# Three pairwise attention phases as planned streams, joined to the rotary attention phase

### What does this kernel compute?

```python
def _L0_gnn_ref(h, adj, W, a):            # L2 and L3 alike
    Wh = einsum('bni,io->bno', h, W)
    s1, s2 = Wh @ a1, Wh @ a2
    e = leaky_relu(s1[:, :, None] + s2[:, None, :], 0.2)
    e = where(adj > 0, e, NEG_BIG)
    return einsum('bij,bjo->bio', softmax(e, axis=-1), Wh)
...
x = x + _L0_gnn_ref(_layernorm(x), adj, ...)   # phase 0, pairwise
x = x + _L0_ffn_ref(_layernorm(x), ...)        # phase 1
x = x + _L1_gnn_ref(_layernorm(x), ...)        # phase 2
x = x + _L1_ffn_ref(_layernorm(x), ...)        # phase 3
x = x + _L2_gnn_ref(_layernorm(x), adj, ...)   # phase 4, pairwise
x = x + _L2_ffn_ref(_layernorm(x), ...)        # phase 5
x = x + _L3_gnn_ref(_layernorm(x), adj, ...)   # phase 6, pairwise
x = x + _L3_ffn_ref(_layernorm(x), ...)        # phase 7 rotary attention and routing, then the experts
```

### Which lines change?

The pairwise phases 0, 4 and 6 get a plan in place of the old table. Their PSUM banks are divided by purpose rather than by buffer set, with one bank each for the transposed input, the projection and the result, and two each for scores and transposed weights. The normalisation moves from VectorE to ScalarE (with a small shift computed on VectorE), and the reciprocal becomes a stage of its own. In the joining of phases, the stages of a planned phase that lie ahead of its first transpose are sorted among the last stages of the phase before it; the layer-norm statistics of a group wait only for that group's update in the phase before.

```diff
-SHIFTED = (5,)
+PLANNED = (0, 4, 5, 6, 7)
+SHIFTED = (0, 4, 5, 6)
...
         def ln_stats(dve, k, i, g):
-            if first(i):
+            if k in PLANNED and k:
+                dve.wait_ge(sem["x_new"], x_phase_done(k - 1) + g + 1)
+                dve.wait_ge(sem["ln_moments"], upto(k, i, g) - NG)
+            elif first(i):
                 dve.wait_ge(sem["x_new"], x_before(k, i, g))
...
+        GAT_XNT, GAT_WH, GAT_OUT = PS[0][0], PS[0][1], PS[1][2]
+        GAT_S, GAT_PT = PS[0][2:4], PS[1][0:2]
...
-            def project(pe, i, g):
-                all_free(pe, k, i, g)
+            def xnT(pe, i, g):
+                if first(i) and g == 0:
+                    pe.wait_ge(sem["x_new"], x_phase_done(k))
+                pe.wait_ge(sem["xn_ready"], upto(k, i, g))
+                if g or not first(i):
+                    pe.wait_ge(sem["xnt_ready"], upto(k, i, g) - 1)
+                for e in range(GRAPHS):
+                    ins = pe_.transpose(slot(GAT_XNT, e), xn[g][:, e, :], s("ident"))
+                ins.then_inc(sem["xnt_psum"], 1)
+
+            def proj(pe, i, g):
                 pe.wait_ge(sem["xnt_ready"], upto(k, i, g))
...
-            return [lambda act, i, g: xnt_copy(act, k, i, g), leak, copy_wh, exps]
+            return {"xcp": xcp, "wh": wh, "leak": leak, "ex": ex, "apply": lambda a, i, g: ln_scale(a, k, i, g)}
...
-        GAT_WAY = "D1.0 D.3 P.5 D.6 T.5 A.7 T.5 T1.0 A.7 A.3 D.9 A1.3 T.5 D.6 T.5 D.8"
+        GAT_PLAN = ("stats:0.00 mom:2.43 shift:6.01 xnT:7.03 apply:9.89 score:10.08 xcp:12.36 proj:14.02 rstd:15.21 "
+                    "leak:17.19 wh:17.59 mx:18.19 ex:23.23 pT:23.25 rec:24.01 ptc:27.90 agg:28.36 upd:34.83 ")
+        GAT_EVERY = 7.24
...
-                emit([(at - 2 * whole, *rest) for at, *rest in left] + turn_of(0))
+                ready = times["xnT"] if letter in "DAP" else 0.0
+                emit([(at, *rest) for at, *rest in left] + [(at - ready, *rest) for at, *rest in turn_of(0)])
...
-                ends = [((t - ITER - parts) + at / whole, g, stage, i) for t in range(ITER, ITER + parts - 1)
+                end = (ITER - 1) * whole + (NG - 1) * whole / NG + max(times.values())
+                return [(t * whole + at - end - 1.0, g, stage, i) for t in range(ITER, ITER + parts - 1)
                         for at, g, stage, i in turn_of(t)]
```

More of the change, by code:

```diff
@@ L262, in ln_moments @@
             dve.wait_ge(sem["ln_stats"], upto(k, i, g))
-            if k in SHIFTED and not first(i):
+            if k in SHIFTED and not (k == 0 and first(i)):
                 dve.wait_ge(sem["xn_ready"], upto(k, i, g) - NG)
@@ L297, in ln_scale @@
             act.wait_ge(sem["ln_shift"], upto(SHIFTED.index(k), i, g))
-            if not first(i):
+            if k or not first(i):
                 act.wait_ge(sem["xnt_psum"], upto(k, i, g) - NG)
@@ L306, in xn_transpose @@
             before = g + 1 - NG
-            if k in (3, 6) and first(i):
+            if k in (1, 3) and first(i):
                 pe.wait_ge(sem["x_new"], x_phase_done(k))
-            elif k in (1, 7) or first(i):
+            elif k == 1 or first(i):
                 pe.wait_ge(sem["x_new"], x_before(k, i, g))
@@ L338, in project @@
                 pe.wait_ge(sem["xnt_ready"], upto(k, i, g))
+                if g or not first(i):
+                    pe.wait_ge(sem["gat_wh"], nth_group(i, g, 1, 0 + l * GROUPS))
                 for e in range(GRAPHS):
-                    ins = pe_.matmul(PS[g][1][:, e * N:(e + 1) * N], xnt[g][:, e * N:(e + 1) * N], s(f"gat{l}_w"),
-                                     start=True, stop=True)
+                    ins = pe_.matmul(slot(GAT_WH, e), slot(xnt[g], e), s(f"gat{l}_w"), start=True, stop=True)
@@ L342, in project @@
                 ins.then_inc(sem["gat_proj"], 1)
-            def scores(pe, i, g):
-                pe_.matmul(PS[g][2][:, :], score_w[:, l, 1, :], xnt[g][:, :], start=True, stop=False)
-                for e in range(GRAPHS):
[L348 to L351, removed]
@@ L353, in transpose, with score @@
-            def transpose(pe, i, g):
-                pe.wait_ge(sem["gat_exp"], upto(l, i, g))
+            def score(pe, i, g):
+                pe.wait_ge(sem["xnt_ready"], upto(k, i, g))
+                if not first(i):
+                    pe.wait_ge(sem["gat_max"], nth_group(i, g, 1, -1 + l * GROUPS))
+                pe_.matmul(GAT_S[g][:, :], score_w[:, l, 1, :], xnt[g][:, :], start=True, stop=False)
+                for e in range(GRAPHS):
+                    pe_.matmul(slot(GAT_S[g], e), slot(xnt[g], e), score_w[:, l, 0, :], start=False, stop=False)
+                pe_.matmul(GAT_S[g][:, :], ident_bf[:, :], maskgroup(i, g), start=False, stop=True).then_inc(sem["gat_score"], 1)
@@ L355, in transpose, with pT, agg @@
+            def pT(pe, i, g):
+                pe.wait_ge(sem["gat_exp"], nth_group(i, g, 1, 1 + l * GROUPS))
                 for e in range(GRAPHS):
-                    ins = pe_.transpose(PS[g][0][:, e * N:(e + 1) * N], A[g][:, e * N:(e + 1) * N], s("ident"))
+                    ins = pe_.transpose(slot(GAT_PT[g], e), slot(A[g], e), s("ident"))
                 ins.then_inc(sem["gat_pt"], 1)
-            def aggregate(pe, i, g):
-                pe.wait_ge(sem["gat_ptc"], upto(l, i, g))
-                pe.wait_ge(sem["gat_wh"], upto(l, i, g))
+            def agg(pe, i, g):
+                pe.wait_ge(sem["gat_ptc"], nth_group(i, g, 1, 1 + l * GROUPS))
+                pe.wait_ge(sem["gat_wh"], nth_group(i, g, 1, 1 + l * GROUPS))
+                if g or not first(i):
+                    pe.wait_ge(sem["x_new"], x_before(k, i, g) + 1)
@@ L362, in aggregate @@
                 for e in range(GRAPHS):
-                    ins = pe_.matmul(PS[g][3][:, e * N:(e + 1) * N], Bb[g][:, e * N:(e + 1) * N],
-                                     Cc[g][:, e * N:(e + 1) * N], start=True, stop=True)
+                    ins = pe_.matmul(slot(GAT_OUT, e), slot(Bb[g], e), slot(Cc[g], e), start=True, stop=True)
                 ins.then_inc(sem["gat_agg"], 1)
-            return [lambda pe, i, g: xn_transpose(pe, k, i, g), project, scores, transpose, aggregate]
+            return {"xnT": xnT, "proj": proj, "score": score, "pT": pT, "agg": agg}
@@ L369, in gat_act, with xcp @@
         def gat_act(k, l):
-            def leak(act, i, g):
[L371 to L379, removed]
+            def xcp(act, i, g):
+                act.wait_ge(sem["xnt_psum"], upto(k, i, g))
+                if not first(i):
+                    act.wait_ge(sem["gat_proj"], nth_group(i, g, 1, -1 + l * GROUPS))
+                if not first(i):
+                    act.wait_ge(sem["gat_score"], nth_group(i, g, 1, -1 + l * GROUPS))
+                act_.activation(xnt[g][:, :], GAT_XNT[:, :], ACT.Copy).then_inc(sem["xnt_ready"], 1)
@@ new lines, in wh @@
+            def wh(act, i, g):
+                act.wait_ge(sem["gat_proj"], nth_group(i, g, 1, 1 + l * GROUPS))
+                if not first(i):
+                    act.wait_ge(sem["gat_agg"], nth_group(i, g, 1, -1 + l * GROUPS))
+                act_.activation(Cc[g][:, 0:W], GAT_WH[:, :], ACT.Copy).then_inc(sem["gat_wh"], 1)
+            def leak(act, i, g):
+                act.wait_ge(sem["gat_score"], nth_group(i, g, 1, 1 + l * GROUPS))
+                act_.activation(Cc[g][:, W:2 * W], GAT_S[g][:, :], ACT.Relu, scale=-0.8).then_inc(sem["gat_leak"], 1)
@@ L380, in exps, with ex @@
+            def ex(act, i, g):
+                act.wait_ge(sem["gat_max"], nth_group(i, g, 1, 1 + l * GROUPS))
+                if not first(i):
+                    act.wait_ge(sem["gat_inv"], nth_group(i, g, 1, -1 + l * GROUPS))
                 for e in range(GRAPHS):
-                    ins = act_.activation(A[g][:, e * N:(e + 1) * N], Bb[g][:, e * N:(e + 1) * N], ACT.Exp,
-                                          bias=row[:, g, e:e + 1], scale=-1.0, accum_out=tot[:, g, e:e + 1])
+                    ins = act_.activation(slot(A[g], e), slot(Bb[g], e), ACT.Exp, bias=row[:, g, e:e + 1], scale=-1.0,
+                                          accum_out=tot[:, g, e:e + 1])
@@ L383, in exps, with mx @@
                 ins.then_inc(sem["gat_exp"], 1)
-            return [lambda act, i, g: xnt_copy(act, k, i, g), leak, copy_wh, exps]
+            return {"xcp": xcp, "wh": wh, "leak": leak, "ex": ex, "apply": lambda a, i, g: ln_scale(a, k, i, g)}
         def gat_dve(k, l):
-            def leaky_max(dve, i, g):
-                dve.wait_ge(sem["gat_leak"], upto(l, i, g))
-                dve_.memset(nothing[:, g:g + 1], 0.0)
+            def mx(dve, i, g):
+                dve.wait_ge(sem["gat_leak"], nth_group(i, g, 1, 1 + l * GROUPS))
+                if not first(i):
+                    dve.wait_ge(sem["gat_agg"], nth_group(i, g, 1, -1 + l * GROUPS))
+                dve_.memset(nothing[:, 2 + g:3 + g], 0.0)
@@ L391, in leaky_max @@
                 for e in range(GRAPHS):
[L393 to L396, removed]
```

(43 more changed lines are left out.)

### What does the profiler show before the change?

One profiled execution on the slowest core, in us unless ns is written; L12 is line 12 of the kernel. 1 busy time (PEld: TensorE's weight loads), 2 busy tenths in 40 slices (PEclk: granted clock), 3 DMA queues, 4 the chain that ended last, 5 costly groups with the idle time before them and its releaser, 6 DMA issues.

```text
span 2778.6 us, 49206 instructions
## 1 busy us (share of the span) xinstructions
PE 2262.7 (81%) x15988; PEld 1727.1 (62%) x15988; DVE 1579.4 (57%) x6162; ACT 1144.9 (41%) x3116; POOL 861.7 (31%) x1068
## 2 busy tenths in 40 slices
PE   4767777767999799999999779998768888399990
PEld 4656665655667577777777665555645665288880
DVE  5755655565999743343333564444745666466665
ACT  2433333342999611111111244553537777134430
POOL 1112222222111033333333310000113776566661
PEclk8978988897999989898999998999979999699995
DMA  5092000001000000000000100000000000122216
GB/s 180 0 394 110 0 0 0 0 0 38 17 19 15 5 1 0 0 0 0 0 0 0 63 0 1 0 0 1 0 1 9 32 25 31 51 65 71 71 53 181
DMA packets 57563, 99.65 MB, mean 36 GB/s; under 512 B 6463, under 2 KB 41285, under 8 KB 57089
## 3 DMA queue, kind: packets, MB, share of 16 engines
q1 hardware_dynamic: 45056, 70.62, 7.3%
q0 software_dynamic: 12416, 27.89, 3.3%
HBM read 42.36 MB, written 58.20 MB: 36 GB/s over the span
## 4 chain that ended last, share of the span: by engine, by line
PE 59%; issue 14%; DVE 13%; POOL 6%; ACT 5%; DMA 3%; DVEq 1%; ACTq 0%; SPq 0%; POOLq 0%
PE ps L1103 13%; PE ps L1998 6%; PE ps L2007 4%; PE ps L1076 3%; PE ps L1069 2%; PE ps L363 2%; ACT A L867 2%; POOL big L667 2%; PE ps L430 2%; DVE A L596 2%; DVE xn L287 2%; DMA x<-x_dram 2%; DVE stats L249 1%; PE ps L796 1%; DVE x L408 1%
## 5 line engine op out<-in xcount | busy, mean ns | idle before, releaser
L272 POOL TENSOR_TENSOR vare<-moments,small 128x4 f32<-128x4 f32 x112 | 22.6, 202 | 788.6 <-DVE moments L267 788.6
L1181 POOL TENSOR_TENSOR B<-B 128x512 f32<-128x512 f32 (+2 forms) x192 | 158.4, 825 | 315.4 <-DVE B L1135 304.2
L326 ACT ACTIVATE xnt<-ps 128x512 f32<-128x512 f32 x80 | 47.8, 597 | 460.5 <-PE ps L317 460.5
L1103 PE MATMUL ps<-big_rounded,A_rounded 128*128 128x512 f32 x512 | 206.5, 403 | 0.0
L2074 POOL DMA_INDIRECT y<-late x160 | 158.6, 991 | 99.7 <-ACT late L2035 59.6
L1135 DVE TENSOR_TENSOR B<-ps,gsm 128x512 f32<-128x512 f32 x128 | 81.5, 685 | 174.8 <-PE ps L1103 174.8
L867 ACT ACTIVATE A<-A,row 128x128 f32<-128x128 f32 x512 | 161.0, 393 | 15.0 <-DVE row L925 13.6
L1103 PE MATMUL ps<-big_rounded,odd_and_o_rounded 128*128 128x512 f32 x512 | 163.1, 400 | 0.0
L1998 PE MATMUL ps<-B_rounded 128*114 128x512 f32 (+1 forms) x480 | 158.6, 412 | 3.2 <-DVE B_rounded L2147 1.6
L287 DVE TENSOR_SCALAR xn<-x,moments,rstd 128x128 f32 (+1 forms) x384 | 132.3, 409 | 43.4 <-POOL rstd L275 42.1
L2165 DVE TENSOR_TENSOR A<-ps,C 114x512 f32<-114x512 f32 (+1 forms) x120 | 82.6, 688 | 104.9 <-ACT C L2029 104.9
(11 more groups left out here) (406 smaller groups left out, 6119.3 us busy)
## 6 DMA issues: line engine op xcount, KB each, us to landing
rows<-late SPq DMA_DIRECT2D x1, 34056.0 KB, 87.8
A<-y SPq DMA_DIRECT2D x16, 512.0 KB, 6.2
big<-big_dram SPq DMA_DIRECT2D x1, 4264.0 KB, 12.8
C<-adj_dram SPq DMA_DIRECT2D x16, 256.0 KB, 2.8
out_dram<-x SPq DMA_DIRECT2D x8, 512.0 KB, 3.8
small<-small_dram SPq DMA_DIRECT2D x1, 4017.5 KB, 12.4
y<-late POOLq DMA_INDIRECT x160, 2.3
big<-down_dram SPq DMA_DIRECT2D x1, 2048.0 KB, 8.0
```

What stands on the lines that cost most here:

```text
L1103: ins = pe_.matmul(PS[g][(2, 0)[e % 2] + b][:, :], h, w[:, j * 2 * W + b * W:j * 2 * W + (b + 1) * W], start=j == 0 and n == 0, stop=j == ...
L1181: pool_.tensor_tensor(t[:, 0:half], t[:, 0:half], t[:, half:2 * half], ALU.add)\
```

### How long did it take before?

| what | value |
|---|---|
| median of 3 runs | 2785.17 us (2780.94 to 2786.39) |
| profiled execution's own time | 2780.41 us |
| its span | 2778.6 us |
| TensorE busy | 2262.7 us, 81% |
| VectorE busy | 1579.4 us, 57% |
| ScalarE busy | 1144.9 us, 41% |
| GpSimd busy | 861.7 us, 31% |

### What was expected?

The prediction took the handing to and fro between engines, with two groups in flight, as the limit. Faster groups 36 us, less 9 us fill and drain, plus 13 us joins: 40 us less, 2745 us, range 2715 to 2784 us.

### What happened to the run time?

The edit saved 2.5% of the run time.

The changed kernel takes 2715.45 us (median of 4 runs, 2711.14 to 2715.49) against 2784.0 us (4 runs) for the kernel before: the ratio is 0.9751, with a 95% interval of 0.9734 to 0.9767. That is 68.6 us less.

A forecast was written before the change was run, and what follows sets the result against it.

The forecast's parts named there:

- The limit before is the hand-over between engines, with none of them full: Steady phase 6: TensorE busy 54.05 of 70 us, VectorE 50.51, ScalarE 35.08; handing over with two groups in flight limits.
- A group would take 5.8 us in place of 6.6: Phases 0, 4 and 6: up to five groups in flight save 12 us a phase, 36 us in all.
- All three engines would have about five microseconds of work a group: Pairwise phases after the change: TensorE about 5.1 us a group, ScalarE 4.9 us, VectorE also about five.
- Moving the normalisation evens the engines out, and this helps: Pairwise phases: normalisation leaves VectorE and adds 1.63 us a group to ScalarE, making 4.9 us there.
- A deeper stream costs 3 us more a phase to fill and drain: Ends of the three pairwise phases: slower filling and draining is charged 3 us a phase, 9 us in all.
- Three joins give 4.5 us each: Joins 4 to 5, 5 to 6, 6 to 7: layer norm moved into the tails hides about 4.5 us each, 13 us.
- The strongest way to the other side: Pairwise phases: single banks and strict orders make each group take the plan's 7.24 us, total about 2815 us; chance slower 0.14.

### Why was the prediction right in kind and too small in size?

The change was forecast to make the kernel faster, 2745 us, with 2715 to 2784 us as the range. It measured 2715.45 us against 2784.0 us for the kernel before, a ratio of 0.9751 (0.9734 to 0.9767). The gain is 69 us where 40 us were forecast, at the very edge of the range.

**Main cause.** The new order of the stages in each engine's list lets more groups overlap, so TensorE stands still much less for the other engines. With the normalisation on VectorE the new plan took 2711.83 us; when the lists alone were put back into the old order, banks, waits and joins kept, it took 2781.8 us (ratios 0.974 and 0.9976 to the kernel before). And with the full change plus one wait that holds each group's first transpose until x of the group three before it is updated, it took 2788.1 us. From first update to last, the three pairwise phases take 226.5 us after and 299.4 us before: 72.9 us, more than the whole gain.

The waits of TensorE's matmuls in a steady stretch of phase 6 show the same (us waited in total, times, longest). First the kernel before, 70 us; L363 is the aggregation, which waits for VectorE's copy of the transposed weights, and L340 the projection, which waits for the update of x:

```profile
PE ps L363 <- DVE B L401: 9.1, 5, 1.8
...
PE ps L340 <- DVE x L408: 5.9, 9, 0.9
```

Then the kernel after, 50 us; L365 is the first matmul of the scores, which waits for ScalarE's copy of the transposed input:

```profile
PE ps L365 <- ACT xnt L394: 3.4, 10, 0.4
```

So 15.0 of 70 us of waiting, about 1.4 us a group, became 3.4 of 50 us, 0.34 us a group.

Point by point:

- **The limit before is the hand-over between engines, with none of them full.** Right. TensorE went from 54.05 of 70 us busy to 46.39 of 50 us, with nearly the same work.
- **A group would take 5.8 us in place of 6.6.** This is the step that failed, a term of the sum that was mis-sized: the rate was forecast to be worth 36 us, and the time from first update to last fell by 72.9 us. In the steady part of phase 6 a group takes 5.22 us where it took 6.62; 45 such intervals are worth 63 us, and the rest of the 72.9 us lies at the ends of the phases. The forecast put TensorE's work at 5.1 us a group and added 0.7 us, because the transposed input of every group passes through a single bank and ScalarE's copy before TensorE can go on. Both terms were too large. The work was 46.39/50 x 5.22 = 4.8 us, partly at a granted clock of 1.00 where it was 0.98. The wait for the copy is there, ten times in 50 us, but it costs TensorE's matmuls only 3.4 us together, 0.34 us a group.
- **All three engines would have about five microseconds of work a group.** True of two. VectorE had 50.51/70 x 6.62 = 4.8 us before, and without the normalisation (1.1 us a group, forty instructions of 340 ns in ten groups) 3.7 us are left; 37.13/50 x 5.22 = 3.9 us were measured.
- **Moving the normalisation evens the engines out, and this helps.** Wrong as a contribution. With it back on VectorE the time was 2711.83 us, not distinguishable from the change. VectorE was then busy 46.32 of 50 us, as full as TensorE (46.40, and 46.39 with the full change), and the groups came no slower: those microseconds fit inside the period on either engine. Done alone in the old order, the move cost 74 us (2859.0 us, ratio 1.0262).
- **A deeper stream costs 3 us more a phase to fill and drain.** From first transpose to first update it was 0.5 us more in phase 6 (14.6 us before, 15.1 us after) and 2.5 us more in phase 4 (15.4 and 17.9 us). In phase 0 it was 6.3 us more, which holds the loss at the start that is told below.
- **Three joins give 4.5 us each, as the layer norm of the next phase (its head) moves into the last groups of the phase before (its tail).** Nearly right where it was looked at: the gaps 4 to 5, 5 to 6 and 6 to 7 shrank by 4.3, 3.4 and 4.4 us. But with the heads put back behind the tails, the kernel took 2719.27 us, only 3.8 us more, and the intervals of the two ratios overlap. Most of the 12.8 us that this added to the gaps came back in other stretches, the pairwise phases among them.
- **Losses that were not forecast.** Three places got slower, 22.9 us together, against which the expert sums of phase 3 took 3.4 us less.

The first loss is at the start. VectorE's list now has the next pair's statistics, which wait for all of x to be loaded, ahead of the first group's maximum (the rows B<-ps,C). The timeline after:

```profile
30.89 3.89 DVE L2463 TENSOR_SCALAR late<-big 128x7168 bf16<-128x7168 int32 x1 [2.15 <-DMA big<-adj_dram]
...
43.29 0.87 DVE L253 BATCH_NORM_STATS2 stats<-x 128x6 f32<-128x128 f32 x4 [8.50 <-DMA x<-x_dram]
...
44.50 0.29 DVE L425 CUSTOM_DVE_ANT_0 B<-ps,C 128x128 f32<-128x128 f32 x1
```

In the kernel before the same maximum ran at 35.31 us, ahead of the mask (the row late<-big). The second loss is at the entry of phase 4, where the change lists the whole tail of phase 3 ahead of the head of phase 4. GpSimd, which adds the expert sums to x, then starts the layer norm's reciprocal root (the row vare) only behind its last addition, and the normalisation and TensorE's first transpose wait for that. First the kernel before, its first transpose of phase 4 against phase 3's last addition to x, then the kernel after:

```profile
1553.53 1.08 PE L317 MATMUL ps<-small,xn 128*128 128x128 f32 x4 [5.19 <-DVE xn L287]
...
1555.94 0.45 POOL L1184 TENSOR_TENSOR x<-x,B 128x128 f32<-128x128 f32 x1
```

```profile
1541.17 0.45 POOL L1218 TENSOR_TENSOR x<-x,B 128x128 f32<-128x128 f32 x1
...
1541.80 0.20 POOL L276 TENSOR_TENSOR vare<-moments,small 128x4 f32<-128x4 f32 x1 [0.18 <-POOL x L1218]
...
1545.12 1.09 PE L350 MATMUL ps<-small,xn 128*128 128x128 f32 x4 [8.10 <-ACT xn L305]
```

Before, TensorE began 2.4 us ahead of the last addition, after it begins 4.0 us behind it. The third loss, in the first pair of phase 1, is a matter of the clock, told below. None of the three was tried by a kernel of its own.

The strongest way to the other side, that every group would take the 7.24 us that the plan gives it, did not come: a plan's spacing is a sorting key, and the steady groups came every 5.22 us.

### What carries over to other kernels?

When no engine is full (here the fullest had 77% of a steady stretch) and waits go round between them, look at the order of each engine's static list first: a stage that stands right behind the one it feeds on waits out a whole round through another engine, and one group's distance between them hides it. Bound the gain by the fullest engine's own work a group, and charge a hand-over only with the part of it that the list leaves uncovered (here 0.34 us a group, where 0.7 us were charged). Then price both ends of the stream separately, since waits on loads and on earlier phases move with the lists; and ask of a moved operation whether its time would still fit inside the period on the engine that it leaves, before it is credited with anything.

### What was not expected of the hardware?

The same instructions ran at different granted clocks in the two kernels, just behind the change. These are the windows of the first pair of phase 1, from the same instruction to the first update, first in the kernel before, then after:

```profile
core 0: us, PE busy (x) PEld busy (x) DVE busy (x) ACT busy (x) POOL busy (x), PEclk, DMA share, GB/s
177.00:219.00 42.00, 35.92 (x264) 32.70 (x264) 25.35 (x55) 15.26 (x34) 8.32 (x12) 0.95 1.01 412
```

```profile
158.00:207.00 49.00, 42.43 (x264) 38.34 (x264) 26.08 (x57) 15.26 (x34) 8.73 (x12) 0.81 0.94 385
```

Both have 264 matmuls, but at a mean granted clock of 0.81 they are busy 42.43 us, at 0.95 only 35.92 us. In the 27 us ahead TensorE had been mostly idle in both (10.5 and 10.9 us busy, clock 0.63 and 0.66). So between the two levels of 1.2 and 2.4 GHz the slower one lasted longer after the same kind of pause, and this cost 6.5 us of busy time, close to the 6.8 us by which that gap grew. The other kernels fall on one side or the other. With the normalisation back on VectorE the gap was 68.9 us, as before the change. With the layer norm's stages put back behind the tails it was 75.8 us, and the same 264 matmuls were busy 42.32 us at a granted clock of 0.81. Why it falls this way in some kernels and not in others is not settled, and as each has one profiled execution, neither is whether it belongs to the kernel or to the execution.

The change also uses seven PSUM banks in the pairwise phases where the kernel before used eight, and is the faster. The Trainium skill, "Perfetto Trace Analysis", section "Matmul Optimizations", advises to use all eight banks for the sake of parallelism. Here the eighth bank was worth nothing that shows: seven banks in the old order, with the new waits and joins, took 2781.8 us against 2787.04 us for eight in that order on the same chip, and with the new order seven banks reached 2715.45 us. What an eighth bank would add to the new order no run shows.
